# Messages in three places and one-hots two groups ahead, in the two attention message stages of a graph network kernel

**Profile.** How to read it: one execution, slowest core, us unless ns; L and a number is a source line. 1 busy time by engine, 2 the same in 40 slices (tenths; PEclk the granted TensorE clock), 3 DMA queues, 4 the chain that set the end, 5 groups by cost and what they waited for, 6 DMA issues and landing times. The chain is left out here.

```text
span 7479.9 us, 69458 instructions
## 1 busy us (share of the span) xinstructions
PE 5101.4 (68%) x19887; PEld 3410.4 (46%) x19888; DVE 3026.2 (40%) x6732; ACT 1132.4 (15%) x2471; POOL 2034.0 (27%) x2121
## 2 busy tenths in 40 slices
PE   0510889959566788987975859947699945547275
PEld 0400444435444343444874635525477644435264
DVE  9910887753503202001110167776611242256501
ACT  0000540000111002001001223320133311100021
POOL 1877000000011221332322047740000057710102
PEclk9999999979778898998987979979799955579587
DMA  3000334337222422442424547745200057745054
GB/s 100 3 3 3 127 120 160 122 118 241 73 100 76 134 86 68 147 136 91 146 72 159 182 128 212 212 121 183 82 17 13 6 163 211 212 120 184 32 199 158
DMA packets 485504, 882.67 MB, mean 118 GB/s; under 512 B 89716, under 2 KB 382672, under 8 KB 482416
## 3 DMA queue, kind: packets, MB, share of 16 engines
q1 hardware_dynamic: 393408, 676.71, 26.6%
q0 software_dynamic: 91824, 202.62, 10.1%
HBM read 625.89 MB, written 253.24 MB: 118 GB/s over the span
## 5 line engine op out<-in xcount | busy, mean ns | idle before, releaser
L1852 PE MATMUL acc<-bufa,bufb 125*128 125x500 f32 (+1 forms) x3060 | 1204.8, 541 | 54.9 <-DMA bufa<-by_src 43.8
L807 POOL DMA_INDIRECT bufa<-tablea,list x832 | 788.2, 947 | 1387.4 <-DVEq L2535 1057.2
L1852 PEld LDWEIGHTS acc<-bufa,bufb 125*128 125x128 f32 x3060 | 543.3, 192 | 602.6 <-issue 545.1
L266 POOL DMA_INDIRECT edges_sorted<-list,slots x448 | 434.9, 971 | 1027.6 <-PE acc L1852 445.6
L2838 PE MATMUL ps<-scratch,bufa 128*125 128x264 f32 x1664 | 440.0, 422 | 241.6 <-DVE bufa L832 149.0
L371 POOL DMA_INDIRECT edges<-scratch,slots x391 | 461.3, 1180 | 280.8 <-DVE scratch L469 153.9
L2838 PEld LDWEIGHTS ps<-scratch,bufa 128*125 128x125 f32 x1664 | 330.8, 204 | 350.4 <-issue 286.8
L1592 DVE TENSOR_TENSOR bufb<-psy,bufb 128x256 f32<-128x256 f32 x160 | 67.9, 425 | 884.8 <-PE psy L1547 884.8
L1547 PE MATMUL psy<-bufb,bufa 128*128 128x256 f32 x1536 | 350.8, 384 | 19.3 <-ACT bufa L1567 19.0
L1536 PE MATMUL psh<-bufa,bufb 128*128 128x256 f32 (+1 forms) x1280 | 350.5, 429 | 14.5 <-DMA bufb<-in_L_ffn_b 14.5
L1397 POOL DMA_INDIRECT bufb<-answers,small x125 | 128.9, 1031 | 841.0 <-PEq L1392 529.1
(11 more groups left out here) (524 smaller groups left out, 7775.5 us busy)
## 6 DMA issues: line engine op xcount, KB each, us to landing
bufa<-by_src SPq DMA_DIRECT2D x100, 1250.0 KB, 5.7
passed<-bufa SPq DMA_DIRECT2D x208, 512.0 KB, 4.0
bufa<-passed SPq DMA_DIRECT2D x208, 512.0 KB, 3.9
bufa<-by_dst SPq DMA_DIRECT2D x60, 1250.0 KB, 9.3
bufb<-in_L_ffn_W SPq DMA_DIRECT2D x128, 512.0 KB, 4.5
by_dst<-bufa SPq DMA_DIRECT2D x50, 812.5 KB, 3.4
by_src<-bufa POOLq DMA_DIRECT2D x30, 1250.0 KB, 6.7
slot<-by_src SPq DMA_DIRECT2D x20, 1250.0 KB, 5.8
```

What stands on the lines that cost most here:

```text
L266: pool.indirect_dma_start(out=m.lsorted, out_offset=bass.IndirectOffsetOnAxis(ap=m.slots[:, c:c + 1], axis=0), in_=m.list[:, c * PF:(c + 1 ...
L807: pool.indirect_dma_start(out=rows(t % RT), out_offset=None, in_=table, in_offset=bass.IndirectOffsetOnAxis(ap=lst[:, t, 0:1].bitcast(I32) ...
L1852: mm = pe.matmul(acc[c % 2][q][:, 0:w], x(k)[:, q * P:(q + 1) * P], ring.of(s)[:B, kk, 0:w], start=(k == 0), stop=(k == NBLK - 1))
```

**Timings so far.**

| what | us |
|---|---|
| median of 3 runs | 7481.33 |
| the profiled execution, whole | 7481.69 |
| its span in the trace | 7479.9 |
| message stage of the third graph layer, 5025.80 to 5325.90 | 300.1 |
| message stage of the fourth graph layer, 6631.20 to 6939.30 | 308.1 |

**Computes.**

```python
out = jax.ops.segment_sum(h_src * attn[..., None], dst, num_segments=n)   # third graph layer
...
msgs = h[src] * alpha[:, :, None]                                          # fourth graph layer
out = jax.ops.segment_sum(msgs, dst, num_segments=N)
```

**Modification.** Three things change in `edge_messages`, and nothing elsewhere.

- `msg` gets three places instead of two, and group n uses place n mod 3. A group's messages wait for group n - 3 instead of n - 2 (`RT // 4` in place of `RT // 2` in the wait).
- The one-hots are made two groups ahead instead of three: step n makes the messages of group n and then the one-hots of group n + 2. The wait of a group's one-hots is the same as before; it now stands one step later.
- The products read the message from its new place.

```diff
-        msg = Arena(m.scratch).take(P, [2 * EG, W])
+        msg = Arena(m.scratch).take(P, [3 * EG, W])
...
                 def messages(i, g):
-                    q0, t0 = (g % 2) * EG, i * RT + g * EG
+                    q0, t0 = (i * RING + g) % 3 * EG, i * RT + g * EG
                     w = a3[:, t0:t0 + EG, :]
                     v.wait_ge(loaded[g], i * 16 + 16)
-                    v.wait_ge(summed, i * RT + (g * EG + EG + RT // 2))
+                    v.wait_ge(summed, i * RT + (g * EG + EG + RT // 4))
...
-                write_groups(v, (messages, 0), (one_hots, 3))
+                write_groups(v, (messages, 0), (one_hots, 2))
...
-                        pe.matmul(ps[:B, ds(banks.at[j], W)], onehot[:, j, :], msg[:, j % (2 * EG), :], start=False,
+                        pe.matmul(ps[:B, ds(banks.at[j], W)], onehot[:, j, :], msg[:, (i * RT + j) % (3 * EG), :], start=False,
```

**Effect.** Run time went down by 1.5%.

The changed kernel takes 7373.83 us (median of 4 runs, 7370.16 to 7376.70) against 7483.18 us of the kernel before beside it: ratio 0.9854, 95% interval 0.9836 to 0.9871, so 109 us faster. The forecast was 7365 us with a range of 7339 to 7396.

The account below looks back on a forecast made before the run. A circle of waits between TensorE and VectorE, not a full engine, was taken to bound two stages; 4.54 and 4.45 us a pair, thirteen pairs each, gave 117 us off 7481.7: 7365 us, range 7339 to 7396.

Parts of the forecast that it names:

- The circle and its terms: TensorE and VectorE waiting for each other in two stages: 2.08 + 1.90 + 7.28 + 5.90 = 17.16 us a pair, first stage.
- clean pair: Two rounds, one long and one short register load, without a slow stretch: 21.70 to 17.16 us; second stage 21.98 to 17.53.
- release: From the start of TensorE's burst until its first group is done and VectorE's one-hots start: 2.08 us.
- VectorE's step: One-hots, copy and message of one group where nothing holds them: 1.82 us in the first stage, 1.89 in the second.
- the long load behind it: Line 857's load at a round's start, once a pair: 5.90 us from the last group's message to the next first product.
- Both edits are needed for the whole gain: One-hots two ahead and three message places together let a round's last message follow TensorE's first group instead of its second.
- Signs that I named: 64 TensorE records without a gap over 0.5 us, pairs of 17.2 and 17.5 us, stages near 241 and 250 us.
- rival D: Slower by the clock: four slow stretches of 1.69 us a pair behind the long load's gap give 7513 us; chance 0.03.
- slow stretches: TensorE bursts at half clock after idle time: 1.0 us a pair kept, at most 1.69; clock bounds 7339 to 7383 us.
- A: TensorE's sequencer cannot run so far ahead; issue and load come 0.9 us later in each pair: 7389 us; chance 0.05.
- B: Loads land late at the higher rate: 7378 us, more if landing always passes 6 us; chance 0.06.
- C: No gain, the message was never late: the one-hots' wait merely moves to the message, time stays 7481 us; chance 0.04.

Follow-up runs that it names:

- the filled kernel: The changed kernel with four spare products ahead of the last tile of each round in front of a long load; 7353.52 us, ratio 0.9827.
- the lead alone: The kernel before with one edit, the one-hots two groups ahead, messages still in two places; 7439.97 us, ratio 0.9945.
- the even table: The changed kernel with bank-table rows 20 numbers apart instead of 18, each beginning at a multiple of 16 bytes; 7278.24 us, ratio 0.9724.

**Why the prediction was right, point by point.**

**The circle and its terms: right.** The clean pair came out at 17.15 us in the first stage, by the sum 17.16. Each term shows in the rows above: release 2.07 (2.08), to the end of the last group's message 3.98 (3.98), VectorE's step 1.81 (1.82), and the long load behind it. In the second stage the changed kernel's clean pair, shown beside the filled kernel's, took 17.55 us, by the sum 17.53. The first stage came to 242.0 us, forecast 241.

**Both edits are needed for the whole gain: right,** by the two kernels that have one each.

**Signs that I named.** The 64 records without a gap came, with 2.55 us behind them (2.9 was named). VectorE's wait before line 832 is 40.9 us where I had said under 40, and what I expected before line 2816 is one wait of 3.2 us. The granted clock of the second stage fell to 0.88, some way towards the sign named for rival D.

**The term that was mis-sized: the clock.** I kept 1.0 us a pair for slow stretches in both stages, with 1.69 us as the most. Mean pairs of rounds, from the start of the first of 11 pairs and the start of the pair behind them, in each stage:

```profile
5041.71 1.59 PE L2838 MATMUL ps<-scratch,bufa 128*125 128x264 f32 x6 [2.53 <-DVE scratch L2820]
...
5240.15 2.04 PE L2838 MATMUL ps<-scratch,bufa 128*125 128x264 f32 x8 [2.51 <-DVE scratch L2820]
...
6591.62 1.59 PE L2838 MATMUL ps<-scratch,bufa 128*125 128x264 f32 x6 [2.82 <-DVE scratch L2820]
...
6802.20 2.12 PE L2838 MATMUL ps<-scratch,bufa 128*125 128x264 f32 x4 [2.83 <-issue]
```

(5240.15 - 5041.71) / 11 = 18.04 us is 0.9 above the clean pair, as kept. (6802.20 - 6591.62) / 11 = 19.14 us is 1.6 above 17.5. Of the 9 us by which the second stage missed its forecast of 250, 13 x (1.6 - 1.0) = 8 are that. The step that failed is the bound, one slow stretch of the old length a pair. In the second stage a stretch could cost nearly twice as much, and in four pairs in a row it did: of the 12 pairs three took 17.5 us, four 18.9 to 19.2 and five 20.4 to 20.6. In the first stage six took 17.1 to 17.3 us and six 18.6 to 18.9. The trace of the kernel before had such a stretch too, which I overlooked when I took the 1.69 us from one burst; here a burst takes 6.74 us, 2.92 more than 3.82:

```profile
6768.12 6.74 PE L2838 MATMUL ps<-scratch,bufa 128*125 128x264 f32 x16 [2.98 <-DVE scratch L2820]
```

TensorE in the second stage of the changed kernel (start us, us, records, idle time before), then a window (us, busy us and records, granted clock), then the two waits of VectorE in the first of these pairs:

```profile
6628.15 17.50 PE L2838 MATMUL ps<-scratch,bufa 128*125 128x264 f32 x64 [2.87 <-DVE scratch L2820]
6648.62 17.51 PE L2838 MATMUL ps<-scratch,bufa 128*125 128x264 f32 x64 [2.96 <-DVE scratch L2820]
6669.19 17.47 PE L2838 MATMUL ps<-scratch,bufa 128*125 128x264 f32 x64 [3.06 <-DVE scratch L2820]
6689.54 17.53 PE L2838 MATMUL ps<-scratch,bufa 128*125 128x264 f32 x64 [2.89 <-DVE scratch L2820]
```

```profile
6629.60:6633.00 3.40, 3.40 (x9) 0.50 0.43 159
```

```profile
6632.07 0.68 DVE L832 TENSOR_TENSOR bufa<-cst,list 128x500 f32<-128x500 f32 x1 [4.19 <-PE ps L2838]
...
6635.02 0.68 DVE L832 TENSOR_TENSOR bufa<-cst,list 128x500 f32<-128x500 f32 x1 [0.98 <-PE ps L2838]
```

After 2.87 us of idle time the burst runs at 0.50, 1.2 GHz, through 6633.0, and 64 records take 17.50 us instead of 14.70. From start to start it is 20.47 us, 3.0 above a clean pair, where I had set 1.69 as the most. The low clock lies on the release: VectorE waits 4.19 us instead of 2.6 for the round's first group and 0.98 us once more, so the last group's message, and the long load with it, come later too. The filled kernel shows that this is all there was in it: with the idle stretch filled the granted clock is 0.98 over the second stage and the stage 237 us long, which is the forecast of 250 less the 13 us kept for the clock. Why the first stage lost less than the second, with nearly the same gap (2.55 and 2.87 us), no run here settles. The length of the gap alone does not decide it: with the lead alone, gaps of 2.8 to 3.1 us stand in front of twelve bursts of the second stage, each of them takes 3.82 us, and the clock over the stage is 0.98.

**The rivals.** *A* did not come: the last group's message ends 3.98 us into a burst of 64 records in 14.60 us, when 3.98 / 0.228 = 17 of the round's 32 records have begun; some 7 of the first three groups are still to start, the last group's 8 are issued behind them, and no gap follows. *B* did not come either: the landing of loads after the first four took 3.7 us, 3.9 before (min/median/max):

```profile
L2800 SPq DMA_DIRECT2D bufa<-passed x99: 319/320/320, 5031.1 to 5251.5; - x99
...
DMA to landing us min/median/max: 3.3/3.7/5.9
```

although the transfer engines' share rose from 0.56 to 0.69; with the even table it rose to 0.82, and VectorE waited for loads 2.6 us in all of its first stage. *C* fell, and the kernel with the third place alone is what it described. *D* named the right place and the right cause, the first burst behind the long load's gap, but far from the point at which it decides: 1.6 us a pair, not 5.5.

**The register load by the Trainium skill.** Runtime: NRT & Kernel Launch, Instruction fetch mechanics, has about 200 ns a register, and by that the forecast would have been near 7400. That page of the Trainium skill, in its Terms, speaks of registers loaded from HBM, the chip's main memory, and the table here lies in SBUF, the core's own memory, so its figure need not hold here. The rows have 0.24 us a register where the table's row begins 8 bytes off and 0.07 us where it does not, and the sum by the rows was nearer.

**What to carry to other kernels.**

When an engine makes two things in one stream, each behind a wait of its own, a further buffer for one of them is worth nothing as long as the other's wait stands ahead of it and names the later event: order the waits first, then count the buffers. Look at what the sequencer does between matmuls as well, since a load of registers that no row of the engine shows can be the longest step of a round. When a circle of waits is opened, look for the largest gap that is left: here it was 2.5 to 3 us long, in front of the load of registers, and what the clock did behind it was the part of the forecast that failed. The bound for such a stretch is better taken from the worst burst of a whole stage than from one that is looked at closely.

**What the runs showed of the hardware.**

A load of 16 registers by TensorE's sequencer takes 1.10 us when its row begins at a multiple of 16 bytes from the table's start and 3.8 us when it begins 8 bytes beside one; moving the rows 20 numbers apart made all 52 of them short and was worth 72 us with the old waits and 96 with the new, where the fuller clock is a part of it. TensorE's sequencer goes through such a load while matmuls issued earlier run, so that the short one cost nothing in a burst of 64 records. And behind a gap of 2.5 to 3 us a pair of rounds could lose up to 3.0 us to the lower clock, in the first stage 1.7 at the most; not every such gap did. With the gap at 1.3 us the same kernel kept the full clock in the window shown and lost none.
